# Order of loads and stores on one issuing queue: residuals and rows asked for ahead of the stores of a step

### What is the reference?

```python
x = _layernorm(x + gin(x, src, dst, eps, W1, b1, W2, b2, gamma, beta))   # relu(h @ W1 + b1) @ W2 + b2, batch norm
x = _layernorm(x + gat1(x))   # two attention layers (4 heads, layernorm + relu, then 1 head)
x = _layernorm(x + gat2(x))   # 4 heads, relu
x = _layernorm(x + gat3(x))   # 4 heads
# attention: h = x @ W; alpha = softmax over the edges of a node of leaky_relu(a_src[src] + a_dst[dst])
#            out[n] = sum of alpha * h[src] + bias
```

### Which lines change?

SP's loop over the steps has four calls. The two loops of loads (residuals, then rows) now come before the two stores (normalised rows, then products). The waits inside each call, the steps at which each is made, and all other engines stay as they were.

```diff
                     for s in range(-3, steps + TO_TAKE + 1):
-                        keep(unit(s - TO_NORM))
-                        store_rows(unit(s - TO_PRODUCT))
                         for v in residual_at.get(s, []):
                             load_residual(v)
                         for v in load_at.get(s, []):
                             load(v)
+                        keep(unit(s - TO_NORM))
+                        store_rows(unit(s - TO_PRODUCT))
```

### What did one profiled run look like?

One profiled execution on the slowest core, in us unless ns is written; L12 is line 12 of the kernel. 1 busy time (PEld: TensorE's weight loads), 2 busy tenths in 40 slices (PEclk: granted clock), 3 DMA queues, 4 the chain that ended last, 5 costly groups with the idle time before them and its releaser, 6 DMA issues. The chain is left out here.

```text
span 4878.4 us, 54635 instructions
## 1 busy us (share of the span) xinstructions
PE 3582.6 (73%) x18056; PEld 2969.8 (61%) x18056; DVE 3135.6 (64%) x6324; ACT 2412.7 (49%) x5027; POOL 3142.6 (64%) x2666
## 2 busy tenths in 40 slices
PE   4999999888999599677776778857757857144352
PEld 4888888777888477556655556646646645033231
DVE  5876632222323788497785677764999668837774
ACT  1333333222333477576675657555656655433443
POOL 3225775877777787387572565534688555876887
PEclk9999999999999899889888889979989978576675
DMA  3223334555543699656673798756788854564552
GB/s 120 106 104 117 108 104 125 139 135 146 153 135 131 229 317 261 181 180 182 153 202 84 209 344 243 242 170 150 257 315 255 240 137 135 201 145 108 168 144 105
DMA packets 293701, 850.96 MB, mean 174 GB/s; under 512 B 61472, under 2 KB 171206, under 8 KB 238886
## 3 DMA queue, kind: packets, MB, share of 16 engines
q1 hardware_dynamic: 158278, 550.97, 30.6%
q0 software_dynamic: 129088, 292.36, 28.0%
q10 hardware_dynamic: 6048, 4.07, 0.3%
HBM read 520.08 MB, written 327.12 MB: 174 GB/s over the span
## 5 line engine op out<-in xcount | busy, mean ns | idle before, releaser
L1127 POOL DMA_INDIRECT f_got<-fast_rows,f_pos x936 | 1088.9, 1163 | 577.5 <-issue 279.6
L1516 PE MATMUL f_psum<-f_WG,f_xTs 128*128 128x264 f32 x2944 | 802.6, 405 | 215.6 <-ACT f_xTs L1453 154.5
L1528 PE MATMUL f_psum<-f_WG,f_xTs 128*128 128x256 f32 x2496 | 686.2, 408 | 228.0 <-ACT f_xTs L1453 183.6
L1516 PEld LDWEIGHTS f_psum<-f_WG,f_xTs 128*128 128x128 f32 x2944 | 525.6, 199 | 355.2 <-ACT f_xTs L1453 173.4
L929 PE MATMUL f_psum<-f_xT,f_W 128*128 128x256 f32 x3136 | 725.2, 385 | 1.3 <-ACT f_xT L871 1.3
L939 PE MATMUL f_psum<-f_W,f_hid 128*128 128x256 f32 x3136 | 711.2, 380 | 8.5 <-DVE f_z L787 8.5
L1528 PEld LDWEIGHTS f_psum<-f_WG,f_xTs 128*128 128x128 f32 x2496 | 460.5, 206 | 340.3 <-ACT f_xTs L1453 197.8
L939 PEld LDWEIGHTS f_psum<-f_W,f_hid 128*128 128x128 f32 x3136 | 597.6, 191 | 90.5 <-issue 8.9
L929 PEld LDWEIGHTS f_psum<-f_xT,f_W 128*128 128x128 f32 x3136 | 592.4, 194 | 77.1 <-ACT f_xT L871 1.7
L512 POOL DMA_INDIRECT f_xg<-x,f_perm x392 | 394.0, 1005 | 348.8 <-PE f_psum L920 201.4
L1505 PE MATMUL f_psum<-f_ident,f_iso 128*128 128x128 f32 x1664 | 266.5, 299 | 440.3 <-ACT f_iso L1439 440.3
(11 more groups left out here) (253 smaller groups left out, 5875.3 us busy)
## 6 DMA issues: line engine op xcount, KB each, us to landing
f_res<-fast_x SPq DMA_DIRECT2D x118, 1024.0 KB
fast_rows<-f_row SPq DMA_DIRECT2D x92, 1056.0 KB, 6.5
f_own<-fast_rows SPq DMA_DIRECT2D x92, 1056.0 KB, 9.1
fast_x<-f_own SPq DMA_DIRECT2D x69, 1024.0 KB, 5.6
fast_x<-f_xg SPq DMA_DIRECT2D x49, 1024.0 KB, 6.2
fast_h<-f_z SPq DMA_DIRECT2D x49, 1024.0 KB, 4.3
f_iso<-fast_h SPq DMA_DIRECT2D x26, 1024.0 KB, 11.4
f_own<-fast_h SPq DMA_DIRECT2D x23, 1024.0 KB, 11.7
```

The source lines that it names most:

```text
L1127: landed(e.indirect_dma_start(got[n % GOT][:, j, :], None, rows_dram[v.t], by_index(pos[k][:, col:col + 1])), f"got_in{n % GOT}")
L1516: e.matmul(p[:, i * 512:i * 512 + RW], xT[n % 3][:, k, i * P:(i + 1) * P], WG[v.t + 1][:, k, :], start=(k == 0), stop=False)
L1528: e.matmul(p[:, at:at + C], xT[n % 3][:, k, i * P:(i + 1) * P], w, start=(k == 0), stop=False)
```

### How long did it take before?

| | |
|---|---|
| median of 3 runs | 4893.64 us |
| profiled execution | 4880.14 us, span 4878.4 us |
| PE busy | 3582.6 us, 73% |
| DVE (VectorE) busy | 3135.6 us, 64% |
| POOL (GpSimd) busy | 3142.6 us, 64% |
| ACT (ScalarE) busy | 2412.7 us, 49% |
| DMA | 850.96 MB, mean 174 GB/s |

### What did the forecast say?

It took the second part to be bound by VectorE, GpSimd and ScalarE in turns, with load waits on the chain: 4893.6 - 30 - 9 + 12 = 4862.6, stated as 4865 us, range 4835 to 4892.

### Did it help?

New time over old: 0.9941, so faster.

The kernel takes 4861.65 us (median of 5 runs, 4855.91 to 4867.57), against 4892.19 us of the kernel before in the same comparison: 0.9941 of before, 95% interval 0.9929 to 0.9953, or about 29 us less. Repeated beside another experiment the change gave 4850.27 against 4882.24 us, 0.9936 (0.9923 to 0.9950).

What follows compares the result with a forecast made beforehand.

Steps and rivals of the forecast that it cites:

- Own rows: Second part, VectorE's eight waits for f_own, 42.0 us: loads ahead of the store go 5.2 us sooner, gaining 30 us.
- Residuals: VectorE's three waits for f_res, 26.7 us: a third, 9 us, is gained, as buffer release also binds a residual.
- The give-back: Stores slip behind residuals, 3.9 us and more; hidden in mid-stage, but three slips at stage ends cost about 12 us.
- The feared other side: Last store of every stage held back 10 us or more, loads gain half: about 4910 us; slower by over 0.2%: 0.14.

### Why was the prediction right, and where its sum was not?

**The cause.** The kernel is 0.6% faster (4861.65 against 4892.19 us, ratio 0.9941) because SP asks for a unit's rows and residual as soon as their buffers are free, and no longer behind two stores that wait for ScalarE's normalisation and last eviction. With the rows alone ahead of the stores the kernel took 4870.18 us, with the residuals alone ahead 4868.07 us, against 4886.2 us: 0.32% and 0.34%, which add up to the whole. The places agree. With the rows alone ahead, the five places where VectorE had waited for own rows gained 26.7 us again and the 11.1 us at one residual were missing; with the residuals alone ahead it was the other way round. What the rows alone lost of their 26.7 us stands mostly at residuals, for which VectorE's wait rose from 26.7 to 41.9 us.

**Own rows: right.** The prediction took 30 us from eight waits of 42.0 us in all, since a load could go 5.2 us sooner, when the last transposes end and not when the stores are out. VectorE's wait fell by 24.5 us; where the time of each unit on VectorE is compared between the two traces, the kernel after wins 26.6 us at five such places. In the trace after, the load goes at 3496.71 us, as the last transposes end at 3496.68. But the argument named only the product store. With the loads ahead of that store and still behind the normalised one the kernel took 4878.56 us against 4886.2, ratio 0.9986, only a quarter of the gain. Both stores had to be passed.

**Residuals: too small.** The prediction took 9 us, a third of 26.7, "because a residual is also bound by the release of its buffer". That step failed in size: most of the wait was not bound by the release. In the 11.1 us wait at 3153 us the buffer had been free since 3122.07 and the ask came at 3138.89, behind stores. In the 15.0 us wait at 2899 us the ask came 6.3 us after the release; asked for 0.03 us after it, the residual still took 23.5 us to land and left 5.2 us of wait, so here the release does bind a part. The wait fell from 26.7 to 7.2 us, and two places alone gave 20.7 us.

**The give-back: near in size, wrong in place.** The prediction took 12 us off at the four stage ends, where gathers wait for the last store, and held that two row buffers hide a late store in mid-stage. The stage ends lost nothing: GpSimd's waits there were 57.1, 85.2 and 54.9 us before, and 57.1, 80.7 and 54.9 us after, and at all four ends the last store went 0.03 us behind ScalarE's last eviction, after as before: nothing held it. It was in mid-stage that the row buffers failed: ScalarE's wait for them rose from 12.8 to 32.6 us. In the comparison by units three steps back cost 17.3 us, all in the stage t = 2 and each behind a gain at a residual. Only the largest, 10.4 us, is a row buffer; the others are another residual that now came late (3.75 us) and ScalarE's normalisation, which VectorE had caught up with (3.19 us). With the rows alone ahead of the stores none of the three came; with the residuals alone ahead all three did (3.2, 3.7 and 8.7 us).

**Why there.** The store behind the 10.4 us had not slipped: it was issued 0.03 us behind ScalarE's last eviction, before and after. It was slow, 27.9 us from issue to landing against 19.0 us before. From 3120 to 3180 us the DMA engines' share was 1.00 to 1.02, and from 3140 to 3160 us GpSimd's gathers had 78.7% of their time and SP's loads and stores 21.1%. Two runs bear on it. With the product store put ahead of the normalised store, ScalarE's wait in that stage fell from 28.5 to 17.3 us, but the residuals' rose from 7.2 to 17.0 us, and the time did not improve (ratio to before 0.9964, against 0.9941). With that order and 23 stores of 1 MB left out of the stage, the waits of all engines for SP's loads and stores there went, and the ratio was 0.9888; since SP's own waits for these stores went with them, it is not shown how much of this is their bytes. The Trainium skill, page "DMA: Bandwidth & Descriptors", section "Issuing engines are not separate DMA queues", says that transfers started by ScalarE, SyncE or GpSimd run on the same 16 DMA engines and interleave. The trace agrees: the shares of GpSimd's and SP's queues, 78.7% and 21.1%, make one whole. A third row buffer was not tried.

**The sum.** 30 + 9 - 12 was forecast, 27 us; the larger steps of the comparison by units make 26.6 + 20.7 - 17.3 = 30.0 us, and smaller ones, 11.4 us back in all, bring the profiled pair to 18.6. The total was near by luck in part: a gain that was taken too small and a loss that was taken too small stood against each other. The feared other side, a late store at every stage end, didn't come about. One thing stays open: in the traces the residuals' gain less the steps back is only 3.4 us, and 7.7 us when the change was measured again, while the kernel with the residuals alone ahead was 17 us faster by its median (10 to 23). Single profiled executions don't settle which is nearer.

### What carries over to other kernels?

On a queue that waits in program order, put what others wait for soonest and what is ready soonest first; a store ahead of a load lends it its own wait. For each exposed load, compare the time of its ask with the time at which its buffer was released: the gap, 5.2, 6.3 and 16.8 us at three places here, is time that a new order can give back, and one must look at every instruction ahead of it, not only the last. The transfer after the ask stays: 23.5 us at the second place. Then look at the DMA share of the stretch where the gain should fall. Where it is 1.00, expect part of the gain to come back as a wait elsewhere: here 17.3 us of steps back followed 20.7 us won at residuals, and a further change of order (the two stores swapped) only moved the waits, while leaving out 23 stores, and SP's waits for them, removed them.

### What did the runs show of the hardware?

- A DMA issue on SP, mostly 0.32 us, took 13.47 us for one product store in a stretch with a DMA share of 1.00, and the next issue on the queue went at its end. The kernel before has one of 14.93 us, at 2883.51 us, where the share was 1.01 too: a long issue itself holds up all that stands behind it.
- A DMA share of 1.00 stood beside 147 GB/s (3140 to 3160 us) and 254 GB/s (3120 to 3140 us), so full engines are to be read from the share and not from the bytes. In the slower stretch GpSimd's gathers had 78.7% of the engines' time and 1.26 of the 2.94 MB.
- Leaving out 23 stores of 1 MB in one stage of 500 us, and SP's waits for them, was worth about 37 us against the same order with them, and 25 us against the change itself in the same comparison (4824.91 and 4850.27 us).
